# A cross-attention's context products: one wait for the context made into four, and the head products' loops exchanged

**Profiler page.** One profiled execution on the slowest core, in us unless ns is written; L12 is line 12 of the kernel. 1 busy time (PEld: TensorE's weight loads), 2 busy tenths in 40 slices (PEclk: granted clock), 3 DMA queues, 4 the chain that ended last, 5 costly groups with the idle time before them and its releaser, 6 DMA issues.

```text
span 470.7 us, 8524 instructions
## 1 busy us (share of the span) xinstructions
PE 450.5 (96%) x3504; PEld 386.5 (82%) x3504; DVE 259.7 (55%) x459; ACT 242.6 (52%) x441; POOL 125.6 (27%) x115
## 2 busy tenths in 40 slices
PE   8999899999999999999987989999999999999997
PEld 7788889999897989899966667898666679778797
DVE  2556323245426232232045798894777766469996
ACT  2567324165445343242113786681888765347872
POOL 1110000002000500000021385895930000019795
PEclk9999999999999999999999999999999999999999
DMA  8916400004300020000039999999000029264000
GB/s 283 398 54 239 179 2 1 0 1 159 111 0 1 13 89 1 1 1 1 1 130 426 350 271 293 420 397 394 11 1 1 2 102 425 101 267 180 0 2 13
DMA packets 13191, 62.65 MB, mean 133 GB/s; under 512 B 1365, under 2 KB 3813, under 8 KB 7392
## 3 DMA queue, kind: packets, MB, share of 16 engines
q1 hardware_dynamic: 11072, 54.31, 30.9%
q0 software_dynamic: 2080, 7.80, 4.6%
HBM read 61.97 MB, written 0.13 MB: 132 GB/s over the span
## 4 chain that ended last, share of the span: by engine, by line
PE 73%; DVE 9%; ACT 5%; POOL 5%; DMA 4%; issue 3%; DVEq 0%; ACTq 0%; POOLq 0%
PE W L1586 20%; PE W L1542 15%; PE W L1745 5%; PE W L1815 4%; POOL w_lo L549 4%; PE W L1869 4%; PE W L1914 3%; DMA arena<-units_dram 3%; PE W L1559 3%; DVE w_lo L983 2%; PE W L1932 2%; PE W L1608 2%; PE W L1465 2%; DVE acts L1153 1%; PE W L1494 1%
## 5 line engine op out<-in xcount | busy, mean ns | idle before, releaser
L1586 PE MATMUL W<-probs_turned_hi,ctx_split_hi 128*128 128x256 f32 x256 | 72.8, 285 | 2.5 <-issue 2.5
L1586 PE MATMUL W<-probs_turned_hi,ctx_split_lo 128*128 128x256 f32 x256 | 72.4, 283 | 0.0
L1586 PE MATMUL W<-probs_turned_lo,ctx_split_hi 128*128 128x256 f32 x256 | 72.4, 283 | 0.0
L1020 DVE TENSOR_TENSOR probs_turned_lo<-W,probs_turned_hi 128x512 fp32r<-128x512 f32 x32 | 20.6, 686 | 64.9 <-ACT probs_turned_hi L690 64.9
L1586 PEld LDWEIGHTS W<-probs_turned_hi,ctx_split_hi 128*128 128x128 f32 x256 | 49.1, 192 | 3.8 <-issue 3.3
L549 POOL TENSOR_TENSOR w_lo<-arena,w_hi 128x320 fp32r<-128x320 f32 x32 | 42.9, 1353 | 30.6 <-ACT w_hi L631 30.4
L558 POOL TENSOR_TENSOR small<-small,const 128x1 f32<-128x1 f32 (+2 forms) x10 | 7.0, 698 | 162.6 <-DVE small L1093 75.2
L983 DVE TENSOR_TENSOR w_lo<-arena,w_hi 128x704 fp32r<-128x704 f32 (+1 forms) x36 | 45.4, 1294 | 7.6 <-ACT w_hi L631 7.3
L1586 PEld LDWEIGHTS W<-probs_turned_lo,ctx_split_hi 128*128 128x128 f32 x256 | 49.1, 192 | 0.2
L1586 PEld LDWEIGHTS W<-probs_turned_hi,ctx_split_lo 128*128 128x128 f32 x256 | 49.1, 192 | 0.0
L709 ACT ACTIVATE pbuf<-W,small 128x1024 f32<-128x1024 f32 x16 | 17.9, 1116 | 59.6 <-DVE small L1040 59.6
(11 more groups left out here) (400 smaller groups left out, 910.2 us busy)
## 6 DMA issues: line engine op xcount, KB each, us to landing
arena<-units_dram SPq DMA_DIRECT2D x22, 1024.0 KB, 12.0
ctxmem<-units_dram SPq DMA_DIRECT2D x16, 1024.0 KB, 14.7
fixed<-units_dram SPq DMA_DIRECT2D x6, 1024.0 KB, 6.4
pbuf<-ctx_dram POOLq DMA_DIRECT2D x4, 512.0 KB, 4.7
ctxmem<-ctxT_dram SPq DMA_DIRECT2D x8, 256.0 KB, 12.9
ctxmem<-ctx_dram SPq DMA_DIRECT2D x2, 1024.0 KB, 17.4
scr<-ctx_dram POOLq DMA_DIRECT2D x3, 512.0 KB, 4.1
vecs<-vectors_dram POOLq DMA_DIRECT2D x1, 1040.0 KB, 7.6
```

Of the source, the lines that this page charges most:

```text
L1020: dve.tensor_tensor(PT[1][at], bank(4 + c).rearrange("p (t m) -> p t m", t=4), f32(PT[0][at]), ALU.subtract).then_inc(ev("pl_sb"), 1)
L1586: mm = pe.matmul(ps, CXN[a][:, t, c * P:(c + 1) * P], PT[z][:, t, :], start=(t == 0 and n == 0), stop=(t == KEYT - 1 and n == 2))
```

**Timings so far.**

| | us |
|---|---|
| median of 3 runs (lowest to highest) | 470.25 (469.62 to 470.93) |
| the profiled execution: its time, its span | 472.51, 470.7 |
| TensorE busy (share of the span) | 450.5 (96%) |
| VectorE, ScalarE, GpSimd busy | 259.7, 242.6, 125.6 |

**Reference program.**

```python
# x (2, 64, 256), context (2, 1024, 512), 16 heads of 64
q = split_heads(x @ Wq) * 64 ** -0.5
k, v = split(context @ Wkv)                # each (2, 1024, 1024)
k = concat(null_k, split_heads(k)); v = concat(null_v, split_heads(v))
attn = softmax(q @ k.T)                    # (2, 16, 64, 1025)
out = merge_heads(attn @ v) @ Wout
out = layernorm(out) * ln_scale + ln_bias
x = x + out
```

**Modification.**

`attend` no longer waits for all four context chunks of its batch before its first matmul: in its first quarter it waits for chunk 4 (of 8) ahead of key tile 0, chunk 5 ahead of tile 2, and so on. `project_heads` goes over the context's quarters in the outer loop and over the two pairs in the inner one, and waits for the copies of three quarters first and for the fourth ahead of the last quarter's matmuls.

```diff
@@ attend(g)
                 pe.wait_ge(ev("pl_sb"), 4 * (g + 1))
-                if g % (GROUPS // B) == 0:
-
-                    pe.wait_ge(ev("ctx_lo"), 8 if g == 0 else CHUNKS)
                 if g == 0:
 
                     pe.wait_ge(ev("ql_sb"), PAIRS)
...
                     for t in range(KEYT):
+                        if g % (GROUPS // B) == c == t % 2 == 0:
+
+                            pe.wait_ge(ev("ctx_lo"), 8 * (g // (GROUPS // B)) + 4 + t // 2 + 1)
                         for n, (a, z) in enumerate(TERMS):
@@ project_heads(g)
-                pe.wait_ge(ev("op_sb"), CT * (g + 1))
-                for jj in range(2):
-                    for c in range(CT):
+                for c in range(CT):
+                    if c == 0 or c == CT - 1:
+
+                        pe.wait_ge(ev("op_sb"), CT * g + (CT if c else CT - 1))
+                    for jj in range(2):
```

**Predicted.** TensorE was taken to bound the kernel where the change acts. Gains of 1.3 + 1.1 + 0.4 us less 0.2 us for added waits made 2.6 us, giving 467.6 us, range 466.4 to 469.5 us.

**Outcome.** Change in run time: -0.28%.

| | before | changed |
|---|---|---|
| median (lowest to highest), 22 runs each, side by side | 470.49 us (469.35 to 474.1) | 469.15 us (467.37 to 471.5) |
| ratio changed / before, 95% interval | | 0.9972 (0.9958 to 0.9985) |
| profiled execution: time, span | 472.51, 470.7 | 471.22, 469.4 |
| mean granted TensorE clock of that execution | 1.000 | 0.993 |

The changed kernel is faster by 1.3 us (0.28%), half of the 2.6 us that were forecast, though its time of 469.15 us lies inside the stated range. A second set of 12 runs gave 469.19 us against 470.89 us, 0.9965 (0.9947 to 0.9983).

What follows compares the result with a forecast made beforehand.

Steps and rivals of the forecast that it cites:

- The wait ahead of the first batch's context products: TensorE's 1.39 us wait before the first batch's context products: only the last context chunk is awaited; gain about 1.3 us.
- The same wait of the second batch: TensorE's 1.10 us wait before the second batch's context products: starting at 152.4 us becomes possible; gain about 1.1 us.
- The last group's head products: End of the attention: three quarters of 1.18 us of TensorE work run under ScalarE's 0.38 us copy; gain about 0.4 us.
- The cost of the waits in the stream: Eight waits in TensorE's stream, met when reached, may cost some hundredths each; estimated 0.2 us in all.
- The four terms: First batch's wait 1.3, second batch's wait 1.1, last group's head products 0.4, less 0.2 for waits in the stream: 2.6 us.
- what stands behind the attention: Stages after the attention: the next stage's weight loads move ahead with the products' end; no separate gain or cost was summed.
- the fear that the loads would keep their own time: Loads busy throughout 260 to 330 us keep their own time, so the gain is swallowed; chance of slower 0.04.
- strongest way to the other side: Loads keep their time or order worse with weight splits; an added 1.5 us wait gives 471.8 us; chance of slower 0.04.

**Why the prediction was right or wrong.**

The forecast was 467.6 us, 2.6 us less than 470.25, with a range from 466.4 to 469.5 us, 0.79 on faster and 0.17 on a change within 0.3%. Side by side the change measured 469.15 us against 470.49 us, -1.3 us, ratio 0.9972 (0.9958 to 0.9985). The time is inside the range and the direction was right, but the change is half of the forecast, and 0.28% is just within the 0.3% that was given 0.17; the interval leaves both outcomes open.

The main causes of the outcome: the attention became 1.97 us shorter, not 2.6 us, because a wait for an output bank came back inside the second batch's products; and behind it TensorE's clock fell to half in 21 of 34 runs instead of 17 of 93, which took back another 0.5 us on average.

**The wait ahead of the first batch's context products, 1.3 us: right.** The 1.39 us ahead of the first context products shrank to 0.04 us. Only the split of the last context chunk had been missing.

**The same wait of the second batch, 1.1 us: this term failed, it was worth 0.56 us.** The wait ahead of the products went (1.10 us), but 0.54 us came back inside them: TensorE waited for ScalarE to copy the first quarter out of its PSUM bank before the third could go in, and that copy stood behind the softmax of row 11, which hung on the same VectorE splits that had been awaited at the front. The prediction asked when each input was there, and not when the output bank would be free.

**The last group's head products, begun while ScalarE still copies their last quarter, 0.4 us:** 0.32 us with the loops exchanged alone.

**The cost of the waits in the stream, estimated at 0.2 us:** 0.22 us were seen for the first batch alone (11.97 against 11.75 us for the same 96 matmuls). The four terms as measured are 1.35 + 0.56 + 0.32 - 0.22 = 2.01 us, and the attention as a whole became 1.97 us shorter (212.63 against 214.60 us) instead of 2.6 us.

**The second step that failed: what stands behind the attention was put at nothing.** The sum ended with the attention; the later stages were to move ahead with it and to cost what they had cost. The move itself came true: the first weight splits of GpSimd on the chain behind it began 271.52 us after the attention's start instead of 272.58 us (1.06 us earlier, which is the attention's 1.97 us less the 0.95 us that the first fall below cost), and the fear that the loads would keep their own time did not. But TensorE's clock did not stay as it was, and neither the forecast nor its strongest way to the other side had a term for that. In the changed kernel's profile the granted clock fell to half (1.2 instead of 2.4 GHz) for about 3.5 us at 252 us and again at 327 us, and the idle matmuls there, which otherwise cost nothing or little, took longer than the waits that they fill: 18 rows of them took 3.3 us on the path (2.17 us off the path at full clock) and 10 took 2.43 us (1.31 us at full clock). Beside an execution of the kernel before at full clock, these two places cost 0.95 and 1.59 us, together more than the whole gain of 1.97 us. Without a fall the gain arrives: the changed kernel with a delay of 1.1 us, profiled at full clock, had an attention 0.87 us shorter than before, and from the attention's start to the end of the kernel it was 0.90 us shorter.

The main cause of what is missing behind the attention is thus the clock: 21 of 34 runs of the changed kernel had a mean granted clock under 1.00, and 17 of 93 of the kernel before. The moment decides, and not what the change does in the attention: with all of it kept, a delay of 1.1 us behind the last context products left 7 of 12 runs with a fallen clock, one of 2.2 us, which puts the later stages back to their old place, one of 12, and one of 4.2 us gave it to all 12 (in its one profile the fall stood near 329.5 us, and not at 252 us). With only the waits of the products taken apart the attention was 1.70 us shorter, but ten of 12 runs had a fallen clock and the time was 469.74 us against 469.93 us.

What TensorE had done before the fall is the same in both kernels: in the self-attention it works in short pieces with waits of 0.46 us for ScalarE and 0.51 us for VectorE between them, and the pieces come 2 us earlier. The Trainium skill, "TensorE: Matmul & The Clock Gate", Part 1, says that the hardware watches TensorE's activity on a schedule that doesn't begin anew with the kernel, so that runs of one kernel differ. The runs agree in that the same kernel shows 1.000, 0.996 and 0.993. They do not agree with a schedule wholly independent of the kernel. In its two profiled executions the changed kernel began the attention at 20.62 and 18.86 us. The clock fell first near 252.0 and 250.2 us, which is 231.4 us behind that start in both, and again 306.5 us behind it in both (read from the granted clock in windows of 0.2 us). And with such a schedule a delay should hardly take the share from 21 of 34 to 1 of 12 and to 12 of 12. What ties the two together no run here shows.

How much of the mean this explains is less sure than that it happens. Over all runs with a known clock, the changed kernel's 34 have a mean of 469.34 us and its 13 at full clock 468.48 us, a loss of 0.86 us; the kernel before has 470.54 us over 93 runs and 470.17 us over its 76 at full clock, a loss of 0.37 us. The difference, 0.5 us, is what the more frequent falls take on average; at full clock the change is worth 1.7 us. The remaining 0.3 us to 1.97 us can be scatter. The runs at full clock of either kernel fall into two groups with a gap between: 40 and 36 of the kernel before with means of 469.46 and 470.95 us, 5 and 8 of the changed kernel with 467.62 and 469.02 us. Within each group the change is worth 1.8 and 1.9 us, and more of the changed kernel's runs happen to be in the later one. What parts the groups isn't shown. Two things of that size were seen in profiles: the start of the attention (the two executions of the changed kernel above took 471.22 and 469.50 us, but 448.78 and 448.84 us from that start on), and a weight load that was awaited until 298 us in one profile of the kernel before and not in the other (449.73 against 448.18 us from that start on).

**What to carry to other kernels.**

A wait taken off the path is worth its length only if the next resource is free: ask of each product not just when its inputs are there, but when its output bank is. And a gain of 2 us in one stage shifts all stages behind it in which TensorE works in short pieces. Where idle matmuls fill its waits, look at the granted clock of many runs before and after: one run with two falls lost more (2.54 us) than the edit had gained (1.97 us). To tell such an effect from the edit's own, put the gained time back as a delay, sized from a row of the trace.

**What the runs showed of the hardware.**

- The share of runs with a half-clock stretch hangs on a shift of one to two microseconds of the same instructions: 17 of 93 at the old moment, 21 of 34 at 2.0 us earlier, 7 of 12 at 0.9 us earlier, 12 of 12 at 2.3 us later, and 1 of 12 when put back to within 0.24 us.
- In two executions of the changed kernel whose attention began 1.76 us apart, the clock fell at the same distances behind that start, 231.4 and 306.5 us.
- Two half-clock stretches can come alone or together; in the profiled runs the mean clock was 1.000 with none, 0.996 with one (three profiles) and 0.993 with two (two profiles).
- Idle matmuls meant to hold the clock are themselves the cost when it falls: at full clock 18 rows in a wait took 2.17 us and cost nothing; at half clock the same 18 rows held the path for 3.3 us.
- An idle 128 x 128 float32 matmul of this kernel is two rows in the trace and 0.22 us, which made one experiment's delay twice as long as meant.
